# Cluster logits turned by VectorE in 32x32 transposes, a quarter at a time, instead of by four TensorE transposes a tile

### Which function is being tuned?

```python
x = x + L0_ffn(L0_cond(x))            # per-sample mixing, base layer, 8 LoRA experts by routing
d = L1_cond(x)                        # gated FFN, F = 1376, with per-sample LoRA
dots = softmax(d @ centroids.T / 0.1, axis=-1)
hits = dots > 0.01
query_sel = any(hits, axis=1); cluster_sel = any(hits, axis=0)
row_sel = cluster_sel[assignments]
out = where(query_sel[:, None] & row_sel[None, :], d @ weight.T + bias, 0)
result = x + out
```

### What does the change do?

The four TensorE transposes and their pass through PSUM go. VectorE turns the logits from one SBUF buffer to another in 32x32 blocks: a quarter (`cl_square`) is four instructions for 32 rows. Two quarters stand in the seam, two in the next tile's chunk 3, and the softmax (`cl_turn`) stands behind the down step served in that chunk. After the last tile everything follows at once. `spare` is freed by ScalarE's copy of the logits, so one count of `SPARE` goes.

```diff
--- before.py
+++ after.py
@@ -51,7 +51,7 @@
     + [("lora_turn", 0)]
 USE = {step: n for n, step in enumerate(FRONT_STEPS)}
 FRONT = len(FRONT_STEPS)
-SPARE = FRONT + 2
+SPARE = FRONT + 1
 HALF = 6
 PART = 4
 
@@ -138,11 +138,17 @@
         if c == 6:
             yield "prep_b", 0, t
         yield from ((s, j, n) for s, j in mid)
+        if c == 3 and not t.first():
+            yield "cl_square", 2, Tile(t.i, t.k - 1)
         yield "up", c, t
+        if c == 3 and not t.first():
+            yield "cl_square", 3, Tile(t.i, t.k - 1)
         yield from ((s, j, n) for s, j in late)
         if c == FC - 1 and n:
             yield "lora_mask", 0, n
         yield "down", c - 1, t
+        if c == 3 and not t.first():
+            yield "cl_turn", 0, Tile(t.i, t.k - 1)
         if c == FC - 1 and n:
             yield "lora_turn", 0, n
     yield from seam_steps(t, n)
@@ -178,9 +184,15 @@
     else:
         yield "dense_home", 0, t
     if t:
-        yield "cl_turn", 0, t
+        yield "cl_square", 0, t
     if n:
         yield "down", 1, n
+    if t:
+        yield "cl_square", 1, t
+    if t and not n:
+        yield "cl_square", 2, t
+        yield "cl_square", 3, t
+        yield "cl_turn", 0, t
 
 
 def first_steps(n):
@@ -249,7 +261,7 @@
 
         given = ranks[:, 1, :].rearrange("p (b e n) -> p b e n", b=BLK, e=E)
         xc = ranks[:, 0, :].rearrange("p (h k n) -> p h k n", h=2, k=KH)
-        cl_t = ranks[:, 0, :]
+        cl_t, cl_tok = ranks[:, 0, :], y_extra[:, 1, :]
         gu_hi, gu_lo = zip(*[pair(f"rank{q}", [P, N]) for q in ("gate", "up")])
         d_raw = sb("d_raw", [P, KD, N])
         bd_raw = d_raw[:, 0:NW, :]
@@ -329,7 +341,7 @@
 
 
         pe = {q: sem("pe_" + q) for q in ("gate", "up", "down", "cond", "head", "turn",
-                                          "base", "lora", "lora_turn", "final", "cluster", "cl_turn", "dense", "best",
+                                          "base", "lora", "lora_turn", "final", "cluster", "dense", "best",
                                           "rows")}
 
         spare_free = sem("spare_free")
@@ -344,6 +356,7 @@
         d_act, d_dve = sem("d_act"), sem("d_dve")
         exp_ready, exp_done, chosen_done = sem("exp_ready"), sem("exp_done"), sem("chosen_done")
         cl_exp = sem("cl_exp")
+        cl_ready, cl_turned = sem("cl_ready"), sem("cl_turned")
         route_step, cl_step, start_step = sem("route_step"), sem("cl_step"), sem("start_step")
         pool_zero, pool_const, pool_lora, pool_mix = (
             sem(q) for q in ("pool_zero", "pool_const", "pool_lora", "pool_mix"))
@@ -932,7 +945,7 @@
                         act.wait_ge(pe["cluster"], t.count(1, 1))
                         copy(cl_t, spare[:]).then_inc(spare_free, 1)
                     elif step == "cl_turn":
-                        act.wait_ge(spare_free, after_front(t) + 2)
+                        act.wait_ge(cl_ready, t.count(1, 1))
                         nc.scalar.activation(cl[:], cl[:], ACT.Exp, scale=1.0 / TEMPERATURE).then_inc(cl_exp, 1)
 
             def prepare(k):
@@ -1049,6 +1062,15 @@
                     heads[:, :, 0:E * R0].rearrange("p b (e r) -> p b e r", e=E), SCALING,
                     shares[:].unsqueeze(3).to_broadcast([P, BLK, E, R0]), ALU.mult, ALU.mult).then_inc(chosen_done, 1)
 
+            def turn_quarter(out, in_, q):
+
+
+                to, of = (x.rearrange("p (b n) -> p b n", b=BLK) for x in (out, in_))
+                rows = slice(q * SEQ, (q + 1) * SEQ)
+                for at in range(0, P, SEQ):
+                    last = nc.vector.transpose(to[at:at + SEQ, :, rows], of[rows, :, at:at + SEQ])
+                return last
+
             def clusters(t):
 
                 def link(ins, n):
@@ -1058,11 +1080,10 @@
                 def wide(x):
                     return x.unsqueeze(2).to_broadcast([P, BLK, CL])
 
-                halves = spare[:].rearrange("p (b m n) -> p b n m", b=BLK, m=2)
-                dve.wait_ge(pe["cl_turn"], t.count(1, 1))
+                halves = cl_tok.rearrange("p (b m n) -> p b n m", b=BLK, m=2)
                 link(nc.vector.tensor_reduce(cl[:], halves, AX.X, ALU.add), 1)
                 link(nc.vector.tensor_reduce(cl_stat[:, 0, :], cl[:], AX.X, ALU.max), 2)
-                nc.vector.tensor_tensor(cl[:], cl[:], wide(cl_stat[:, 0, :]), ALU.subtract).then_inc(spare_free, 1)
+                nc.vector.tensor_tensor(cl[:], cl[:], wide(cl_stat[:, 0, :]), ALU.subtract).then_inc(cl_ready, 1)
                 dve.wait_ge(cl_exp, t.count(1, 1))
                 link(nc.vector.tensor_reduce(cl_stat[:, 1, :], cl[:], AX.X, ALU.add), 3)
                 link(nc.vector.reciprocal(cl_stat[:, 2, :], cl_stat[:, 1, :]), 4)
@@ -1190,7 +1211,7 @@
                             ranks[:, 1, :].rearrange("p (b n) -> p b n", b=BLK),
                             spare[:].rearrange("p (b n) -> p b n", b=BLK),
                             block_mask[:].rearrange("p s c -> p (s c)").unsqueeze(1).to_broadcast([P, BLK, P]),
-                            ALU.mult).then_inc(spare_free, 3 if t.first() else 1)
+                            ALU.mult).then_inc(spare_free, 2 if t.first() else 1)
                         for q in range(2):
                             dve.wait_ge(hi["lora"], t.count(2, q + 1))
                             for place, raw, high in zip(*(rank_halves(x, q) for x in
@@ -1230,6 +1251,12 @@
                         last.then_inc(d_dve, 1)
                         dve.wait_ge(hi["d"], t.count(1, KD + 1))
                         minus(da_lo[:], d_raw[:].rearrange("p k n -> p (k n)"), da_hi[:]).then_inc(lo["d"], 1)
+                    elif step == "cl_square":
+                        dve.wait_ge(spare_free, after_front(t) + 1)
+                        last = turn_quarter(cl_tok, cl_t, j)
+                        if j == BLK - 1:
+                            last.then_inc(cl_turned, 1)
+                            dve.wait_ge(cl_turned, t.count(1, 1))
                     elif step == "cl_turn":
                         clusters(t)
 
@@ -1528,13 +1555,6 @@
                             mm = product_packed(spare[:], ct[:, k, :], cols(da, k * N, (k + 1) * N),
                                                 k == 0, k == KD - 1)
                         mm.then_inc(pe["cluster"], 1)
-                    elif step == "cl_turn":
-                        ten.wait_ge(spare_free, after_front(t) + 1)
-                        passed(ten)
-                        for b in range(BLK):
-                            mm = nc.tensor.transpose(spare[:, b * P:(b + 1) * P], cl_t[:, b * P:(b + 1) * P],
-                                                     ident[:])
-                        mm.then_inc(pe["cl_turn"], 1)
                     elif step == "dense":
 
                         if j == 0:
@@ -1569,7 +1589,7 @@
             dense(1, 1)
             dense(1, 2)
             ten.wait_ge(sel_step, 1)
-            ten.wait_ge(spare_free, SPARE * TILES + 2)
+            ten.wait_ge(spare_free, SPARE * TILES + 1)
             nc.tensor.transpose(spare[0:CL, 0:P], best_1, ident[:]).then_inc(pe["best"], 1)
             ten.wait_ge(evacuated, 1)
             dense(1, 3)
```

### What did one profiled run look like?

How to read it: one execution, slowest core, us unless ns; L and a number is a source line. 1 busy time by engine, 2 the same in 40 slices (tenths; PEclk the granted TensorE clock), 3 DMA queues, 4 the chain that set the end, 5 groups by cost and what they waited for, 6 DMA issues and landing times.

```text
span 1274.8 us, 20728 instructions
## 1 busy us (share of the span) xinstructions
PE 1265.3 (99%) x6791; PEld 1090.9 (86%) x6791; DVE 743.5 (58%) x1477; ACT 565.7 (44%) x1097; POOL 433.7 (34%) x451
## 2 busy tenths in 40 slices
PE   9899999999999999999999999999999999999998
PEld 8788888888888888888888888888888888888887
DVE  7656555664566555675566645665566645453553
ACT  4444335443454435453354435544354434442452
POOL 6744224342333323342242423442243313430000
PEclk9999999999999999999999999999999999999999
DMA  7554425543454425543364434544354434551494
GB/s 217 179 165 110 138 79 166 149 126 111 128 152 130 139 78 153 163 125 109 109 173 129 137 87 143 158 127 121 86 179 125 128 96 124 161 173 65 148 346 149
DMA packets 132221, 177.91 MB, mean 140 GB/s; under 512 B 52561, under 2 KB 68562, under 8 KB 130066
## 3 DMA queue, kind: packets, MB, share of 16 engines
q1 hardware_dynamic: 118034, 147.86, 37.8%
q0 software_dynamic: 14080, 28.73, 8.5%
HBM read 152.39 MB, written 24.12 MB: 138 GB/s over the span
## 4 chain that ended last, share of the span: by engine, by line
PE 97%; DVE 2%; ACT 0%; issue 0%; DVEq 0%
PE bank L1305 30%; PE bank L1306 29%; PE bank L1307 29%; PE bank L1456 2%; PE bank L1372 1%; PE bank L1446 1%; PE bank L1493 1%; PE bank L1458 1%; PE bank L1322 1%; PE bank L1323 1%; PE bank L1448 1%; PE bank L1374 1%; DVE da L983 0%; PE bank L1487 0%; PE bank L1535 0%
## 5 line engine op out<-in xcount | busy, mean ns | idle before, releaser
L712 POOL DMA_INDIRECT b_raw<-b_gu,lora_now x352 | 367.2, 1043 | 685.5 <-DVE bup_lo L983 580.2
L1305 PE MATMUL bank<-act_hi,wdown_hi 128*128 128x512 f32 x352 | 141.4, 402 | 0.0
L1305 PE MATMUL bank<-x_hi,wgate_hi 128*128 128x512 f32 x352 | 140.2, 398 | 0.5 <-DVE wgate_lo L983 0.5
L790 ACT ACTIVATE wup_hi<-w_raw 128x512 fp32r<-128x512 f32 x88 | 55.6, 632 | 191.1 <-PE bank L1307 191.1
L1305 PE MATMUL bank<-x_hi,wup_hi 128*128 128x512 f32 x352 | 139.2, 396 | 0.0
L1306 PE MATMUL bank<-x_lo,wup_hi 128*128 128x512 f32 x352 | 137.8, 391 | 0.0
L1306 PE MATMUL bank<-act_lo,wdown_hi 128*128 128x512 f32 x352 | 137.6, 391 | 0.0
L1306 PE MATMUL bank<-x_lo,wgate_hi 128*128 128x512 f32 x352 | 137.6, 391 | 0.0
L1307 PE MATMUL bank<-act_hi,wdown_lo 128*128 128x512 f32 x352 | 137.5, 391 | 0.0
L1307 PE MATMUL bank<-x_hi,wgate_lo 128*128 128x512 f32 x352 | 137.3, 390 | 0.0
L1307 PE MATMUL bank<-x_hi,wup_lo 128*128 128x512 f32 x352 | 137.1, 389 | 0.0
(11 more groups left out here) (264 smaller groups left out, 3085.7 us busy)
## 6 DMA issues: line engine op xcount, KB each, us to landing
w_raw<-w SPq DMA_DIRECT2D x264, 256.0 KB, 2.9
d_raw<-x_cols SPq DMA_DIRECT2D x32, 256.0 KB, 4.5
x_scratch<-d_raw SPq DMA_DIRECT2D x32, 256.0 KB, 2.1
x_raw<-x_rows SPq DMA_DIRECT2D x30, 256.0 KB, 2.8
ag_raw<-a_gu SPq DMA_DIRECT2D x120, 64.0 KB, 2.5
d_scratch<-d_raw SPq DMA_DIRECT2D x7, 1024.0 KB, 5.3
ad_raw<-a_dn SPq DMA_DIRECT2D x120, 48.0 KB, 1.9
b_raw<-b_gu,lora_now POOLq DMA_INDIRECT x352
```

The source lines that it names most:

```text
L712: nc.gpsimd.indirect_dma_start(b_raw[:, a, w, q * P:(q + 1) * P], None, b_rows, bass.IndirectOffsetOnAxis(lora_now[:, rows.par, 2 + q, w:w ...
L790: return nc.scalar.activation(out, in_, ACT.Copy)
L1305: nc.tensor.matmul(out, w[0], x[0], start=first, stop=False, skip_group_check=True)
```

### How long did it take before?

| | |
|---|---|
| median of 3 runs | 1276.66 us (1275.81 to 1276.87) |
| profiled execution | 1276.4 us, span 1274.8 us |
| TensorE matmul (PE) busy | 1265.3 us, 99% of the span, 6791 matmuls |
| VectorE (DVE) busy | 743.5 us, 58% |
| ScalarE (ACT) busy | 565.7 us, 44% |
| chain that ended last | PE 97%, DVE 2% |
| granted TensorE clock | 1.0 |

### Faster or slower?

The edit cost 1.6% of the run time.

The changed kernel takes 1297.3 us (median of 4 runs, 1297.2 to 1297.36) against 1276.61 us before: ratio 1.0161, 95% interval 1.0149 to 1.0174. It is 20.7 us slower. The profiled execution has a span of 1295.8 us against 1274.8 us.

A forecast was written before the change was run, and what follows sets the result against it. TensorE was taken to bound the kernel: 1276.7 - 3.6 (transposes) + 13 (two waits in six tiles) + 1.5 (last tile) = 1287.6 us, told as 1286 us, range 1273.5 to 1292.

The forecast's parts named there:

- TensorE bounds the kernel, and the transposes cost it 0.45 us a tile: TensorE, busy 99% of the span, carries 97% of the chain of waits; four transposes cost it 0.45 us.
- A wait at cond 2: Softmax ahead of cond 1's reduction: 3.6 us of VectorE work against 2.4 us of slack, a wait of about 1.2 us.
- A wait at cond 3 through the Silu's table load: Chunk 4's Silu load, 1.28 us, delays its product and cond 2's reduction, needed at cond 3: about 1 us.
- The quarters mostly fall into idle gaps: The quarters ahead of the softmax on VectorE mostly fall into idle gaps; no cost was put on them.
- The last tile loses 1.5 us: No next tile hides sixteen transposes, 4.5 us ahead of the choice of clusters; dense blocks cover part, 1.5 us allowed.
- the gain: Time taken from TensorE by dropping its transposes: 0.45 us a tile, 3.6 us for eight tiles.
- the second wait: The wait at cond 3 in six tiles, put at about 1 us and called the least certain.
- the step down: From the sum of 1287.6 us to a forecast of 1286, as the second wait was the least certain.
- The strongest way to the other side: VectorE and ScalarE catch up before cond 2, no new wait arises, only the gain stays: about 1273.5 us; faster 0.2.

### Why was the prediction wrong in size, and what slowed the kernel?

The main cause is the place of the softmax on VectorE and ScalarE. In the kernel before it lay in the seam and ended 5.4 us before TensorE took up the first cond step (218.39 and 223.77 us). The change put it between chunk 3's down work and the reduction of cond 1, 3.6 us of work on VectorE where the next result had 2.4 us to spare. In each of six tiles TensorE then waited at three steps of the next tile's front where it had not waited before: 0.47 us at cond 1, 1.28 us at cond 2, 0.93 us at cond 3. With the softmax alone (but for its first reduction) moved to chunk 8, the last two waits were gone, and the kernel took 1280.55 us in place of 1297.3: six tiles became 2.66 us shorter each, 16 us in all. The other loss is the turning itself, done by VectorE in sixteen instructions and 5 us a tile; with each quarter of it (four instructions) made a plain copy the kernel took 1289.27 us, 8 us less. The four transposes a tile that were taken from TensorE gave about 3.5 us back. 16 + 8 - 3.5 = 20.5 us, of 20.7 measured.

Point by point:

- *TensorE bounds the kernel, and the transposes cost it 0.45 us a tile.* Right: the stretch from the seventh tile's cluster matmul to the last tile's, which got no new wait, was 0.44 us shorter.
- *A wait at cond 2, as 3.6 us of softmax meet 2.4 us of slack: 1.2 us.* The mechanism was right and shown (gone when the softmax moved away, unmoved when only the table load or the turns went). The profile shows 1.3 us idle, and the loss is more: moving the softmax brought 2.66 us a tile, the table load alone 1.15, which leaves 1.5 us for this wait.
- *A wait at cond 3 through the Silu's table load: about 1 us.* Right in size: 0.93 us idle; with the exp made a plain copy that needs no table the wait was gone, a tile was 1.15 us shorter and the kernel took 1290.57 us. The load is needed for the wait, but it is the smaller part of the lateness: the Silu of chunk 4 started 5.9 us later than before (238.04 against 232.16), and without the load it was still 4.5 us late (236.65), behind the mix part that VectorE's softmax had held up. The Trainium skill, page "ScalarE: Activation LUTs", section "What ACT_TABLE_LOAD costs", gives 1283 ns for the load, and a drain of some 1380 ns beside it. The trace agrees on the load (1.28 us). It has no such drain: the load at 236.75 follows a copy of 0.31 us begun at 236.42, and the Silu starts at 238.04.
- *The quarters mostly fall into idle gaps.* This step failed. A quarter takes 1.25 us. The first two fell into gaps. The third began in a gap at 223.45 but ran 0.65 us past the end of chunk 3's up product (ScalarE, released by TensorE, went on at 224.05, VectorE at 224.71), and the fourth stood ahead of cond 0's reduction and held back the PSUM bank `spare` for cond 1: the reduction began at 227.66 in place of 225.58, TensorE was idle for 0.47 us, a tile lost 0.69 us, 4.1 us in all, for which the sum had nothing. With each quarter a plain copy this wait was gone.
- *The last tile loses 1.5 us.* This term was mis-sized: 3.8 us (3.35 in the stretch to the end, and 0.45 that the gain had counted there). Sixteen turns took 5.05 us, where 4.5 had been put, and the softmax behind them began 2.6 us later after the last cluster matmul than before; the two dense blocks covered only 0.9 us of it (before, the maxima were ready at 1200.79 and TensorE took them up at 1201.71): TensorE had nothing left at 1219.07 and waited 2.0 us for the best clusters. Behind that wait it ran at a lower clock for some 3.7 us. With the softmax of the other tiles moved and the same wait, but the clock kept, the stretch to the end was 0.9 us shorter, so about 2.9 of the 3.8 us are the waiting and 0.9 went with the clock.
- *The sum was 1287.6, told as 1286 because the second wait was the least certain.* No row stood behind that step down of 1.6 us.

The prediction counted the waits by their idle time. Each costs about 0.22 us more (0.69 for 0.47, 1.15 for 0.93, 1.5 for 1.3). Ahead of a wait the last matmul is 0.28 us long, and the next would have started 0.12 us after it, not 0.28; and the first matmul behind the wait takes 0.36 to 0.39 us in place of 0.28. The two make 0.24 to 0.27 us, near the 0.22. For eighteen waits this is 4.0 us.

The account, in us: cond 1 took 4.1 where nothing was said, cond 2 took 9.1 where 7.2 was said, cond 3 took 6.9 where 6 was said, and the last tile 3.8 where 1.5 was said; the step down was 1.6, and 0.5 lie ahead of the change. 4.1 + 1.9 + 0.9 + 2.3 + 1.6 + 0.5 = 11.3 us, the distance from 1286 to 1297.3, but for some 0.2 us of rounding (the two waits were added up as 13, not 13.2). The 0.5 us is not explained. It is there within the first 15 us of the program (a matmul that started at 14.52 started at 15.07), and the kernel with the softmax moved to chunk 8, the same up to there, did not have it.

The strongest way to the other side, that VectorE and ScalarE would catch up before cond 2, did not occur: VectorE had no idle stretch over 0.48 us between 223.45 and 236.11.

### What carries over to other kernels?

Work taken from the bounding engine is worth what that engine's timeline shows, here 0.45 us a tile; but work handed to a helper engine is paid by whatever stands next in that engine's order. Before moving a chain, read when the next result behind its new place was ready, when it was wanted, and compare the slack with the whole chain, with the table loads that the move puts ahead of other functions, and add about 0.2 us for each new wait. Where a second result stands behind the first (here cond 3 behind cond 2), carry the lateness of the first one on to it. Look at the last tile by itself: it has no next tile to hide work behind.

### What did the runs show of the hardware that was not expected?

TensorE's clock fell behind a wait of 2 us, ahead of which the engine had been busy for 10.14 of 10.20 us. Windows of the changed kernel around the wait for the best clusters (columns: stretch, its length, busy us and instructions of PE, PEld, DVE, ACT, POOL, granted clock, DMA share, GB/s), and TensorE's timeline behind it:

```profile
1208.70:1218.90 10.20, 10.14 (x44) 8.18 (x44) 6.55 (x21) 2.48 (x4) 0.00 (x0) 1.00 0.28 103
1218.90:1221.00 2.10, 0.17 (x1) 0.00 (x0) 1.89 (x6) 2.10 (x2) 0.00 (x0) 1.00 0.00 0
1221.00:1225.60 4.60, 4.54 (x13) 3.35 (x13) 4.53 (x7) 1.32 (x1) 0.00 (x0) 0.63 0.08 11
```

```profile
1221.06 0.30 PE L1593 MATMUL bank<-ident,ad_raw 128*64 128x128 f32 x1 [1.99 <-DVE ad_raw L1292]
1221.11 0.48 PE L1332 MATMUL bank<-da,base_hi 128*128 128x512 f32 x1
...
1222.66 0.63 PE L1333 MATMUL bank<-da,base_hi 128*128 128x512 f32 x1
1223.09 0.63 PE L1334 MATMUL bank<-da,base_lo 128*128 128x512 f32 x1
...
1225.08 0.39 PE L1333 MATMUL bank<-da,base_hi 128*128 128x512 f32 x1
```

A 512-column matmul follows the next after 0.43 us there and after 0.23 us at the end: the lower level, 1.2 GHz, for some 3.7 us, then 2.4 GHz again. From the transpose to the row choice it is 4.57 us, where the kernel before took 2.95. The kernel with the exp made a plain copy had it too (granted clock 0.66 from 1215 to 1220 us, its wait ended at 1214.24), but the profiled execution of the one with the softmax moved to chunk 8 kept 1.00 behind an equal wait of 2.00 us, and its stretch to the end is 86.15 us, 0.9 us shorter than the 87.04. So an idle time of that length at this place may or may not cost the clock. Even one kernel may do both: of the six executions with the softmax moved, the four with a mean granted clock of 1.000 took 1279.82 to 1280.57 us, the two with 0.999 took 1281.55 and 1282.0; where their clock fell is not on record. The eighteen waits in the tiles, 1.4 us at most, did not lower it: from 200 to 1190 us the granted clock of the changed kernel is 1.00.

The group of the turns in the view by lines:

```profile
L1071 DVE STREAM_TRANSPOSE y_extra<-ranks 32x128 f32<-32x128 f32 x128 | 38.7, 302 | 4.9 <-ACT ranks L803 2.9
```

A turn of only 32 partitions and 128 elements each takes 302 ns, as much as an ordinary instruction on 128 partitions and 128 elements (0.28 us for a subtraction, 0.22 for a copy), so a 512x128 turn in such pieces is sixteen times 0.3 us, where four 128x128 transposes took TensorE 0.45 us. The Trainium skill, page "VectorE: DVE Perf Modes", section "The three transpose paths", gives 311 ns for 128x128 bf16 on VectorE in 32x32 blocks. The trace has nearly that time for a quarter of the partitions in fp32; no run here has the 128-partition form.
